# Layer norms by aggregated moments and a GpSimd power, Newton's steps for the head norms alone, and turns written out

## The chip, the cores and the metric

The kernel runs on one core of a Trainium2 chip. A core has five engines that work side by side, each through its own instructions in order: TensorE (PE, matrix products, with its weight loads as PEld), VectorE (DVE), ScalarE (ACT), GpSimd (POOL) and SyncE (SP, which issues DMAs here). They wait for each other on semaphores only. The metric is the device time of one execution in microseconds (us).

## What is computed

Sixteen sequences of 128 tokens with 256 channels each go through two blocks:

```
# block 0: conditioned attention with unit-length heads, then an MLP
x = x + attn(_ln(x) * (scale1 + 1.0) + shift1) * gamma1
h = _gelu_tanh((_ln(x) * (scale2 + 1.0) + shift2) @ Wfc1.T + bfc1)
x = x + (h @ Wfc2.T + bfc2) * gamma2
# inside attn, 16 heads of 16 channels
qn = q / jnp.maximum(jnp.linalg.norm(q, axis=-1, keepdims=True), 1e-12) * sm
kn = k / jnp.maximum(jnp.linalg.norm(k, axis=-1, keepdims=True), 1e-12)
# block 1: a third layer norm, then attention with rotated q and k and a window mask
h = (x - mu) * jax.lax.rsqrt(var + LN_EPS)
h = h * (1.0 + scale[:, None, :]) + shift[:, None, :]
```

Each sequence so needs three layer norms (one row of mean and variance per token, over 256 channels) and 32 head norms per token.

## The kernel before

**Stages and turns.** The work on one sequence is cut into eight stages: A1, A2, A3 (attention of block 0), M1, M2 (its MLP) and C1, C2, C3 (attention of block 1). In turn t, stage s works on sequence t - OFF[s], with OFF from 0 (A1) to 7 (C3), so 23 turns (0 to 22) run the sixteen sequences through, and turns 7 to 15 hold all eight stages. In each turn every engine does its part of each active stage in an order that is written by hand (turn_pe, turn_act, turn_dve, turn_pool, turn_sp). Semaphores count sequences, so an engine can run ahead of another only as far as buffers allow. Turns 8 to 13 run in a loop of two turns per pass whose waits and addresses come from registers; the other turns are written out (function turns). TensorE holds its turns twice, for a mask that hides something and for one that doesn't, and branches once on a flag.

**PSUM.** The six PSUM areas are shared out by the table USES in the order in which PE uses them within a turn. bank_free makes PE wait until the last user of an area has been read.

**One turn on PE:** turn the normalised x of A1 (xn_A) to channels (line 1050, tokens_to_channels), then the attention outputs on_C and on_A (line 1127) and xn_C, xn_M; fc2 (line 1145); the row maxima cmax_C and cmax_A (line 1135, max_to_rows); o_A (line 1119); the q, k, v product of A1 (lines 1171 to 1176); the first half of fc1 (line 1158), and so on to the scores of A and C at the turn's end.

**Norms.** VectorE takes `bn_stats` of x for each of the three norms of the next turn (line 704), and the sums of squares of the 32 heads of A1 (line 710). `variances` (lines 723 to 749) forms the three means and variances from the raw statistics with eight instructions on three columns, puts the variances into `rin` beside the 32 head sums, and `newton` (lines 751 to 766) takes three Newton steps for 1/sqrt on all 35 columns at once. ScalarE then normalises at the end of its turn (`normalize`, line 451): xn_M, xn_A, xn_C for the next turn. VectorE goes on with the heads: head_scales (qsc, line 830), unit_vectors (tmpA, line 837), the rotations of C1, then dup_A (lines 844 and 845), which needs ScalarE's copy of tmpA to f16 (stkA, line 514). After that come tmpC (875), the GELU polynomial z (926), v_C, dup_C (879, 880), the residual of C3 (921), the GELU gate (930, needs ScalarE's tanh, line 539), the score maxima mx_A (887), the divisions on_C and on_A (915), mx_C, and the four small cmax instructions (895, 900).

**GpSimd** subtracts high parts from values (lines 358, 380, 387, 393) and does the residual additions of A and M (368, 375).

## Time and profile before

| | |
|---|---|
| three runs | 495.31, 497.24, 498.27 us (median 497.24) |
| the profiled execution | 493.04 us, of which the span from its first to its last instruction is 491.2 us |
| busy within the span | PE 382.6, PEld 264.7, DVE 348.9, ACT 305.7, POOL 153.5 us |
| mean granted TensorE clock | 0.909 of full speed |

The profile's page gives busy times and groups. The trace behind it can be asked for the instructions of an engine in order of time, each with the idle time before it and what ended that (in brackets); for groups of instructions by line and shape; and for busy time by stretch. An arrow `out<-in` names tiles. A duration reaches into the start of the next instruction: on VectorE the next one starts some 0.08 us before the end of an independent one.

### The profile page before, as it was taken

To read this page: it belongs to the slowest core of one execution; us is meant where nothing else is said; L and a number is where in the kernel's file an instruction comes from. 1 tells how busy PE (TensorE), PEld (TensorE's weight loads), DVE (VectorE), ACT (ScalarE), POOL (GpSimd) and SP (SyncE) were. 2 spreads that over 40 slices of the span, in tenths; PEclk is the share of its full clock that TensorE was granted. 3 is DMA by queue.
4 is the path that set the end of the run, shared out by engine and by line. 5 is a ranking of instruction groups with operands and counts; after the bars stand their busy time and mean duration, and the time that the engine had idled before them with its cause. 6 is when DMAs were issued, how large, how long until landed. Compare 5 with 4: busy or idle time off the path is not lost. (4 is left out here: it accounts for less than half of the span.)

```text
span 491.2 us, 12103 instructions
## 1 busy us (share of the span) xinstructions
PE 382.6 (78%) x4109; PEld 264.7 (54%) x4109; DVE 348.9 (71%) x974; ACT 305.7 (62%) x643; POOL 153.5 (31%) x203
## 2 busy tenths in 40 slices
PE   0277464768787979898898989898989889778655
PEld 0252333446565656666665757576666657455432
DVE  2626759575568697988879797979797876776441
ACT  1012344555757687877879797979797786773332
POOL 2001111133425253444352525344353325322100
PEclk9997677759597999999999999999999999988577
DMA  7931010101010100101010100101010100000000
GB/s 228 372 119 28 22 44 2 45 1 43 1 47 1 45 1 4 55 4 56 4 54 11 44 31 24 53 1 53 3 56 5 55 16 23 33 13 1 13 13 21
DMA packets 14710, 20.21 MB, mean 41 GB/s; under 512 B 3204, under 2 KB 9512, under 8 KB 14408
## 3 DMA queue, kind: packets, MB, share of 16 engines
q1 hardware_dynamic: 12582, 17.17, 10.6%
q10 hardware_dynamic: 2082, 2.44, 1.5%
q8 instruction: 27, 0.44, 0.4%
q14 instruction: 19, 0.16, 0.1%
HBM read 17.18 MB, written 2.16 MB: 39 GB/s over the span
## 5 line engine op out<-in xcount | busy, mean ns | idle before, releaser
L509 ACT ACTIVATE p_all<-scores 128x1024 f32<-128x1024 f32 x64 | 65.4, 1066 | 10.4 <-PE scores L1098 10.4
L380 POOL TENSOR_TENSOR stkA<-tmpA,stkA 128x256 f16<-128x256 f32 x32 | 21.4, 688 | 117.8 <-ACT stkA L514 117.8
L393 POOL TENSOR_TENSOR gl<-z,gh 128x1024 f16<-128x1024 f32 x16 | 34.1, 2131 | 62.3 <-ACT gh L544 58.4
L528 ACT ACTIVATE u<-general,b_fc 128x128 f32<-128x128 f32 x128 | 36.8, 384 | 11.4 <-PE general L1158 11.4
L887 DVE TENSOR_REDUCE mx_A<-scores 128x8 f32<-128x1024 f32 x32 | 37.7, 1220 | 2.8 <-PE scores L1085 1.3
L496 ACT ACTIVATE sq<-general 128x512 f32<-128x512 f32 x16 | 9.6, 597 | 47.4 <-PE general L1173 47.4
L887 DVE TENSOR_REDUCE mx_C<-scores 128x8 f32<-128x1024 f32 x32 | 37.6, 1216 | 0.4 <-PE scores L1085 0.3
L1145 PE MATMUL general<-w_fc2h,gh 128*128 128x256 f16 x128 | 37.0, 289 | 0.9 <-POOL gl L393 0.8
L1145 PE MATMUL general<-w_fc2h,gl 128*128 128x256 f16 x128 | 36.6, 286 | 0.0
L1145 PE MATMUL general<-w_fc2l,gh 128*128 128x256 f16 x128 | 36.5, 285 | 0.0
L1158 PE MATMUL general<-xh_M,w_fc1h 128*128 128x128 f16 x256 | 35.3, 220 | 1.3 <-POOL xl_M L358 0.7
L1158 PE MATMUL general<-xh_M,w_fc1l 128*128 128x128 f16 x256 | 35.2, 219 | 0.0
L1158 PE MATMUL general<-xl_M,w_fc1h 128*128 128x128 f16 x256 | 35.2, 219 | 0.0
L704 DVE BATCH_NORM_STATS2 st<-x_res 128x6 f32<-128x256 f32 (+1 forms) x48 | 20.4, 424 | 20.0 <-POOL x_res L375 20.0
L1200 PE MATMUL general<-p_all,v_A 128*32 128x128 f32 x512 | 19.9, 303 | 16.6 <-DVE tmpA L837 16.6
L387 POOL TENSOR_TENSOR stkC<-tmpC,stkC 128x256 f16<-128x256 f32 (+1 forms) x32 | 20.0, 642 | 39.5 <-ACT stkC L520 39.5
L710 DVE TENSOR_REDUCE rin<-sq 128x32 f32<-128x512 f32 x16 | 11.0, 686 | 24.2 <-ACT sq L496 24.2
L358 POOL TENSOR_TENSOR xl_A<-x_A,xh_A 128x256 f16<-128x256 f32 x16 | 10.7, 669 | 52.1 <-ACT xh_A L468 52.1
L1200 PEld LDWEIGHTS general<-p_all,v_A 128*32 128x32 f32 x512 | 15.1, 120 | 21.2 <-issue 14.5
L539 ACT ACTIVATE s<-z 128x1024 f32<-128x1024 f32 x16 | 17.0, 1063 | 15.1 <-DVE z L926 15.1
L1223 PE MATMUL scores<-idh,stkA 128*128 128x128 f16 x256 | 20.1, 241 | 5.5 <-POOL stkA L380 4.4
L1233 PEld LDWEIGHTS general<-idh,stkC 128*128 128x128 f16 x160 | 9.8, 101 | 25.7 <-POOL stkC L387 25.7
(202 smaller groups left out, 1145.7 us busy)
## 6 DMA issues: line engine op xcount, KB each, us to landing
gb_A<-gamma_rows SPq DMA_DIRECT2D x16, 256.0 KB, 3.3
gb_M<-gamma_rows SPq DMA_DIRECT2D x16, 256.0 KB, 3.5
raw_fc<-in_wfc SPq DMA_DIRECT2D x2, 1024.0 KB, 9.0
out<-x_res SPq DMA_DIRECT2D x16, 128.0 KB, 1.7
x_res<-in_x SPq DMA_DIRECT2D x1, 1792.0 KB, 15.9
p_all<-in_wada SPq DMA_DIRECT2D x4, 256.0 KB, 8.3
p_all<-in_wada SPq DMA_DIRECT2D x2, 512.0 KB, 9.0
raw_qkv<-in_wqkv ACTq DMA_DIRECT2D x1, 768.0 KB, 8.6
```

Source lines behind the costliest of these rows:

```text
L380: pool.tensor_tensor(stkA[:, k, :, 16 + 16 * k:32 + 16 * k], tmpA[:].rearrange("p (k h d) -> p k h d", k=2, d=D)[:, k], stkA[:, k, :, 0:16 ...
L387: pool.tensor_tensor(stkC[:, hs, 16 + 16 * k:32 + 16 * k], heads16(tmpC[:])[:, hs], stkC[:, hs, 0:16], ALU.subtract).then_inc(sems["C", "l ...
L393: pool.tensor_tensor(GLo[:], Z[:], GH[:], ALU.subtract).then_inc(sems["M", "glo"], 1)
L509: act.activation(P[stage][:, k], S[k][:], ACT.Exp).then_inc(sems[stage, f"e{k}"], 1)
L528: ins = act.activation(U[:, k, :], G[:, BANK["fc1" + ab], (k % 4) * 128:(k % 4 + 1) * 128], ACT.Identity, bias=b_fc1[:, k:k + 1], scale=1. ...
L539: act.activation(S2[:], Z[:], ACT.Tanh, scale=GELU_C).then_inc(sems["M", "tanh"], 1)
L704: dve.bn_stats(st[:, "AMC".index(s), :], xrow(b)).then_inc(sems[s, "stats"], 1)
L887: dve.tensor_reduce(m3[:, :, 4 * k:4 * k + 4], S[k][:].rearrange("p r (t q) -> p r t q", q=128), AX.X, ALU.max).then_inc(sems[stage, f"m{k ...
L1145: ins = pe.matmul(G[:, BANK["fc2"], 0:C], g[:, k, :], w[:, k, :], start=(k == 0 and i == 0), stop=(k == NH - 1 and i == 2))
L1158: ins = pe.matmul(G[:, BANK["fc1" + ab], (k % 4) * 128:(k % 4 + 1) * 128], w[:, j, k * 128:(k + 1) * 128], x_[:, j, :], start=(i == 0 and ...
L1200: ins = pe.matmul(G[32 * j:32 * j + 32, BANK["pv_A"], (h // 4) * 128:(h // 4 + 1) * 128], V["A"][:, par, h, :], P["A"][:, t // 4, h % 2, ( ...
L1223: ins = pe.transpose(S[1][:, kq, t * 64:(t + 1) * 64].bitcast(F16), stkA[:, kq, 2 * t:2 * t + 2, :].rearrange("p h w -> p (h w)"), idh[:])
```

## The change

- **Moments.** After each `bn_stats` VectorE runs `bn_aggr` on it, which gives mean and variance of that norm (`moments`, 128x2). The eight small instructions and the one for -mean*root are gone, and so are four memsets at the start.
- **Power.** GpSimd takes each variance, adds epsilon (128x1), and raises it to the power -0.5 (128x1, `inverse_deviation`). It does so for A, C and M of the next turn, in that order, after xl_C and before the subtraction into stkA (line 380 before).
- **Normalising** moves from ScalarE to VectorE, as one `tensor_scalar` 128x256 per norm with two per-partition operands (x - mean) * rstd: xn_A right after tmpA, xn_C and xn_M after the residual of C3 and ahead of the GELU gate.
- **Newton** runs on 32 columns, and only in turns with A1 (before: also in turns 16 to 19).
- **Turns** are all written out, with constants for waits; PE's waits for PSUM areas come from a record of the last user (`take`) in place of the table walk. Who waits for whom there is the same.

```diff
-            def normalize(stage, b):
-
-                k = "AMC".index(stage)
-                wait(act, sems[stage, "xt"], b)
-                act.activation(xn[stage][:], xrow(b), ACT.Identity, bias=nmr[:, k:k + 1], scale=root[:, k:k + 1]
-                               ).then_inc(sems[stage, "xn"], 1)
...
+            def inverse_deviation(stage, b):
+
+                k = "AMC".index(stage)
+                pool.wait_ge(sems[stage, "mom"], b + 1)
+                wait(pool, sems[stage, "xn"], b)
+                pool.tensor_scalar(vpe[:, k:k + 1], moments[:, k, 1:2], EPS1 if stage == "C" else EPS0, None, ALU.add
+                                   ).then_inc(sems[stage, "vpe"], 1)
+                pool.wait_ge(sems[stage, "vpe"], b + 1)
+                pool.tensor_tensor(rstd[:, k:k + 1], vpe[:, k:k + 1], power[:], ALU.pow).then_inc(sems[stage, "rstd"], 1)
...
                 if "C1" in on_:
                     low("C", b["C1"])
+                for stage in ("A1", "C1", "M1"):
+                    if stage in stages(turn + 1):
+                        inverse_deviation(stage[0], turn + 1 - OFF[stage])
                 if "A1" in on_:
                     low_parts_A(b["A1"], 0)
...
-                layer_norm("M", "M1")
-                layer_norm("A", "A1")
-                layer_norm("C", "C1")
...
+                dve.bn_stats(st[:, k, :], xrow(b)).then_inc(sems[s, "stats"], 1)
+                dve.wait_ge(sems[s, "stats"], b + 1)
+                wait(dve, sems[s, "rstd"], b)
+                wait(dve, sems[s, "xn"], b)
+                dve.bn_aggr(moments[:, k, :], st[:, k, :]).then_inc(sems[s, "mom"], 1)
+
+            def normalize(stage, turn):
...
+                dve.wait_ge(sems[s, "rstd"], b + 1)
+                wait(dve, sems[s, "xt"], b)
+                dve.tensor_scalar(xn[s][:], xrow(b), moments[:, k, 0:1], rstd[:, k:k + 1], ALU.subtract, ALU.mult
+                                  ).then_inc(sems[s, "xn"], 1)
...
+            def head_roots(b):
+
+                dve.wait_ge(sems["A", "n2"], b + 1)
+                dve.tensor_scalar(rin[:], rin[:], 1e-24 * WS * WS, None, ALU.max).then_inc(roots_done, 1)
+                dve.wait_ge(roots_done, ROOT_STEPS * b + 1)
+                dve.tensor_scalar(root[:].bitcast(I32), rin[:].bitcast(I32), -0.5, float(RSQRT), ALU.mult, ALU.add
+                                  ).then_inc(roots_done, 1)
+                for k in range(3):
+                    dve.wait_ge(roots_done, ROOT_STEPS * b + 2 + 3 * k)
+                    dve.tensor_tensor(rtmp[:], root[:], root[:], ALU.mult).then_inc(roots_done, 1)
...
-                variances(turn)
-                newton(turn, 0, 8)
-                if "A1" in on_:
+                    head_roots(b["A1"])
                     head_scales(b["A1"])
                     unit_vectors(b["A1"])
+                normalize("A1", turn + 1)
...
                 if "C3" in on_:
                     add_attention(b["C3"])
+                normalize("C1", turn + 1)
+                normalize("M1", turn + 1)
                 if "M1" in on_:
                     gelu_gate(b["M1"])
...
-            with eng.Fori(PEEL, LOOP_END - 1, 2) as t:
-                body(t, PEEL % 2)
-                body(t + 1, (PEEL + 1) % 2)
...
+            for t in range(LAST):
+                body(t)
```

VectorE in a turn with all stages (turn 7), from the gated MLP output to the first Newton step; `st` holds raw statistics, `rin` what the root is taken of. Before:

```order
L937 SCALAR_TENSOR_TENSOR upd_M<-general,gb_M 128x256
L704 BN_STATS st<-x_res 128x6
L937 SCALAR_TENSOR_TENSOR upd_A<-general,gb_A 128x256
L704 BN_STATS st<-x_res 128x6 x2
L710 TENSOR_REDUCE rin<-sq 128x32
L731 TENSOR_TENSOR msum<-st 128x3
L732 TENSOR_TENSOR mdif<-st 128x3
L733 TENSOR_TENSOR msq<-st 128x3
L735 TENSOR_SCALAR mean<-msum 128x3
L736 SCALAR_TENSOR_TENSOR msq<-msq,eps 128x3
L740 TENSOR_SCALAR rin<-rin 128x32
L741 TENSOR_TENSOR mdif<-mdif 128x3
```

The same place of the changed kernel:

```order
L865 SCALAR_TENSOR_TENSOR upd_M<-general,gb_M 128x256
L659 BN_STATS st<-x_res 128x6
L663 BN_AGGR moments<-st 128x2
L865 SCALAR_TENSOR_TENSOR upd_A<-general,gb_A 128x256
L659 BN_STATS st<-x_res 128x6
L663 BN_AGGR moments<-st 128x2
L659 BN_STATS st<-x_res 128x6
L663 BN_AGGR moments<-st 128x2
L680 TENSOR_REDUCE rin<-sq 128x32
L685 TENSOR_SCALAR rin<-rin 128x32
L687 TENSOR_SCALAR root<-rin 128x32
L691 TENSOR_TENSOR rtmp<-root 128x32
```

The three aggregations moved ahead of the head sums, and what stood between those and the root is one instruction.

VectorE later in the same turn, from v_C to the score maxima. Before:

```order
L855 TENSOR_SCALAR v_C<-general 128x4x16
L879 COPY stkC<-stkC 128x16x16
L880 COPY stkC<-stkC 128x4x16
L921 TENSOR_TENSOR x_res<-general,x_res 128x256
L930 SCALAR_TENSOR_TENSOR z<-s,u 128x1024
L887 TENSOR_REDUCE mx_A<-scores 128x2x4 x2
```

The same place of the changed kernel:

```order
L783 TENSOR_SCALAR v_C<-general 128x4x16
L807 COPY stkC<-stkC 128x16x16
L808 COPY stkC<-stkC 128x4x16
L849 TENSOR_TENSOR x_res<-general,x_res 128x256
L673 TENSOR_SCALAR xn_C<-x_res,moments,rstd 128x256
L673 TENSOR_SCALAR xn_M<-x_res,moments,rstd 128x256
L858 SCALAR_TENSOR_TENSOR z<-s,u 128x1024
L815 TENSOR_REDUCE mx_A<-scores 128x2x4 x2
```

Two normalisations now stand between the residual and the gate.

## Rows read from the trace of the kernel before

**Rows 1.** The page's busy times: us, share of the span, instructions.

```profile
PE 382.6 (78%) x4109; PEld 264.7 (54%) x4109; DVE 348.9 (71%) x974; ACT 305.7 (62%) x643; POOL 153.5 (31%) x203
```

**Rows 2.** Busy by turn: stretch, length, PE, PEld, DVE, ACT, POOL, clock, DMA.

```profile
140.80:165.40 24.60, 20.05 (x228) 15.04 (x226) 18.50 (x50) 16.09 (x38) 9.54 (x12) 0.86 0.04 12
...
257.90:280.90 23.00, 20.88 (x256) 14.76 (x253) 19.69 (x53) 18.65 (x42) 9.56 (x12) 1.00 0.08 29
...
350.10:373.10 23.00, 20.87 (x257) 14.81 (x255) 19.28 (x51) 18.72 (x41) 9.56 (x12) 1.00 0.11 31
```

**Rows 3.** Timeline of PE, a loop turn: start, us, engine, line, tiles, [idle before].

```profile
253.53 0.22 PE L1135 MATMUL general<-idh,cmax_C 128*32 128x128 f16 x1 [0.17 <-DVE cmax_C L900]
...
272.73 0.38 PE L1127 MATMUL general<-idf,on_C 128*128 128x128 f32 x2
...
276.62 0.22 PE L1135 MATMUL general<-idh,cmax_C 128*32 128x128 f16 x1
```

**Rows 4.** Timeline of ACT in the same turn.

```profile
258.51 1.14 ACT L528 ACTIVATE u<-general,b_fc 128x128 f32<-128x128 f32 x4 [0.33 <-PE general L1158]
...
263.27 0.68 ACT L514 CAST stkA<-tmpA 128x512 f16<-128x512 f32 x1
...
266.89 1.06 ACT L539 ACTIVATE s<-z 128x1024 f32<-128x1024 f32 x1 [0.67 <-DVE z L926]
```

**Rows 5.** Timeline of DVE in the same turn.

```profile
257.89 0.69 DVE L710 TENSOR_REDUCE rin<-sq 128x32 f32<-128x512 f32 x1 [0.30 <-ACT sq L496]
...
262.00 0.17 DVE L830 TENSOR_TENSOR qsc<-root,sm 128x16 f32<-128x16 f32 x1
...
263.99 0.23 DVE L844 COPY stkA<-stkA 128x256 f16<-128x256 f16 x1
...
267.98 1.23 DVE L930 SCALAR_TENSOR_TENSOR z<-s,u 128x1024 f32<-128x1024 f32 x1
...
271.90 0.43 DVE L915 TENSOR_TENSOR on_C<-general,rcp_C 128x256 f32<-128x256 f32 x1
...
275.82 0.66 DVE L900 SCALAR_TENSOR_TENSOR cmax_C<-mx_C,cmax_C 128x16 f16<-128x16 f32 x1
```

**Rows 6.** DVE by line and form: busy us, mean ns, idle before.

```profile
L704 DVE BATCH_NORM_STATS2 st<-x_res 128x6 f32<-128x256 f32 x30 | 12.7, 424 | 12.6 <-POOL x_res L375 12.6
L758 DVE TENSOR_TENSOR rtmp<-root 128x35 f32<-128x35 f32 x63 | 12.3, 195 | 2.2
...
L678 DVE TENSOR_SCALAR msk_rel<-msk,msk_max 128x128 f32<-128x128 f32 x1 | 0.3, 285 | 0.0
...
L683 DVE TENSOR_SCALAR qb_r<-q_b 1x256 f32<-1x256 f32 x1 | 0.3, 281 | 0.0
```

**Rows 7.** Timelines: ACT in turn 1, PE in turn 4.

```profile
56.45 0.62 ACT L514 CAST stkA<-tmpA 128x512 f16<-128x512 f32 x1 [2.98 <-DVE tmpA L837]
...
130.77 0.66 PE L1050 MATMUL general<-idf,xn_A 128*128 128x128 f32 x2 [0.44 <-ACT xn_A L451]
```

**Rows 8.** Timelines in turn 19: PE, DVE, ACT, PE.

```profile
450.39 0.49 PE L1188 MATMUL general<-w_l1l,xh_C 128*128 128x384 f16 x2
...
452.94 0.56 DVE L868 TENSOR_TENSOR rot<-general,sin_s 128x160 f32<-128x160 f32 x2
...
454.46 0.46 ACT L520 CAST stkC<-tmpC 128x320 f16<-128x320 f32 x1 [1.06 <-DVE tmpC L875]
...
456.27 1.23 PE L1233 MATMUL general<-idh,stkC 128*128 128x128 f16 x10 [1.75 <-DVE x_res L921]
```

**Rows 9.** Timeline of POOL in the loop turn of rows 3 to 5.

```profile
264.03 1.34 POOL L380 TENSOR_TENSOR stkA<-tmpA,stkA 128x256 f16<-128x256 f32 x2 [6.45 <-ACT stkA L514]
...
275.71 0.74 POOL L368 TENSOR_TENSOR xg_M<-x_res,gb_M 128x256 f32<-128x256 f32 x1
```

**Rows 10.** One line's instructions: form, count, min/median/max ns, first and last start.

```profile
L900 DVE SCALAR_TENSOR_TENSOR cmax_C<-mx_C,cmax_C x16: 169/657/661, 157.9 to 476.0; 128x16 f16<-128x16 f32 x16
```

**Rows 11.** Timeline of PE at its first product in turn 0.

```profile
24.98 0.69 PE L1050 MATMUL general<-idf,xn_A 128*128 128x128 f32 x2 [9.52 <-issue]
```

More of the change, by code:

```diff
@@ L259, in at, with turns @@
+        BANK = {use: bank for use, (bank, _) in HOME.items()}
+        def stages(turn):
+            return [s for s, k in OFF.items() if 0 <= turn - k < NB]
+        def turns(body):
+            for t in range(LAST):
+                body(t)
         def at(b):
-            return bass.ds(b, 1) if not isinstance(b, int) else slice(b, b + 1)
+            return slice(b, b + 1)
         def xrow(b):
@@ L751, in newton @@
[L751 to L766 removed]
+                wait(dve, sems["A", "qsc"], 2 * b)
@@ L1045, in later_products, with take @@
                 ins.then_inc(p_pe, 1)
+            held = {}
+            def take(use, batches):
+                bank, steps = HOME[use]
+                for done, n in held.get(bank, ()):
+                    pe.wait_ge(done, n)
+                held[bank] = [(sems[stage, step], b + 1) for stage, b in batches.items() for step in steps.split()]
             def tokens_to_channels(stage, b, bank, col):
@@ L1136, in max_to_rows, with fc2 @@
                              idh[:]).then_inc(sems[s, "ct"], 1)
-            def fc2(b, turn):
+            def fc2(b):
                 pe.wait_ge(sems["M", "glo"], b + 1)
-                if isinstance(b, int) and b == 0:
+                if b == 0:
                     pe.wait_ge(w_split, 6)
-                bank_free(pe, "fc2", turn)
+                take("fc2", {"M": b})
                 for k in range(NH):
@@ L1147, in fc2, with fc1 @@
                 ins.then_inc(sems["M", "fc2"], 1)
-            def fc1(b, turn, half):
+            def fc1(b, half):
                 ab = "ab"[half]
                 pe.wait_ge(sems["M", "xl"], b + 1)
-                if isinstance(b, int) and b == 0:
+                if b == 0:
                     pe.wait_ge(w_split, 4)
-                bank_free(pe, "fc1" + ab, turn)
+                take("fc1" + ab, {"M": b})
                 for k in range(4 * half, 4 * half + 4):
@@ L1257, in turn_pe @@
                 if "M1" in on_ or "C1" in on_:
-                    bank_free(pe, "xt_MC", turn)
+                    take("xt_MC", {s[0]: b[s] for s in ("M1", "C1") if s in on_})
                 if "C1" in on_:
@@ L1265, in turn_pe @@
                 if "M2" in on_:
-                    fc2(b["M2"], turn)
+                    fc2(b["M2"])
                 if "A2" in on_ or "C2" in on_:
-                    bank_free(pe, "ct", turn)
+                    take("ct", {s[0]: b[s] for s in ("A2", "C2") if s in on_})
                 if "C2" in on_:
@@ L1319, in _ @@
             with pe.Else():
-                turns(pe, lambda turn, par: turn_pe(turn, par, False))
+                held.clear()
+                turns(lambda turn: turn_pe(turn, False))
 KT = 8
-ROOT_STEPS = 19
-SM_MIN = 5
-SILU = 8
-MASK_ROW = 13
-QB_PARTS = 19
-CONSTS = 22
-ADA1 = 25
-BV_WIDE = 26
-SLOT_READ = 33
-GAM_ROWS = 37
+ROOT_STEPS = 11
+SM_MIN = 1
+SILU = 4
+MASK_ROW = 9
+QB_PARTS = 15
+CONSTS = 18
+ADA1 = 21
+BV_WIDE = 22
+SLOT_READ = 29
+GAM_ROWS = 33
 def _tables():
```

355 lines of the change are left out of this document (139 added, 216 removed), and 7 rows, old and new, of the table USES.

## The prediction

> **What bounds the kernel now.** I read the busy times first [rows 1]: four engines between 62% and 78%, TensorE the busiest, none full. Then busy time by turn [rows 2]. The reader sees that a full turn takes some 23.0 us, with PE 20.9, DVE 19.7 and ACT 18.7 us busy and the clock at 1.00; nine of 23 turns look so, which makes the full turn the thing to explain. No engine fills it, so a ring of waits through several of them does. The timelines give that ring. PE starts cmax_C at 253.53 after a wait of 0.17 us for DVE, and again at 276.62: 23.09 us [rows 3]. Between them PE does o_A, the q, k, v product and the first half of fc1, and ACT starts on fc1 at 258.51, having waited for PE [rows 4]. ACT is then busy without a gap until stkA, 263.27 to 263.95. DVE starts dup_A on it at 263.99 [rows 5] and is busy without a gap until the cmax instructions, of which cmax_C's last ends at 276.48; PE starts on it at 276.62. PE + ACT + DVE = 5.0 + 5.4 + 12.6 = 23.0. So the ring enters DVE at dup_A, and **everything that DVE does between the head sums and dup_A lies beside it**: the Newton steps fill the time in which ACT works. A second, nearly tight branch leaves DVE at on_C: it ends at 272.33, and PE starts its transpose at 272.73 [rows 3, 5], with 0.4 us to spare, then goes through fc2 to the same cmax.
>
> **Newton without the norms.** From the head sums to qsc DVE now takes 262.00 - (257.89 + 0.69) = 3.42 us [rows 5]. After the change 11 dependent instructions of 195 ns with 35 ns between them (2.2 us of idle over 63) [rows 6] remain: 2.53 us. That is 0.9 us less per turn with A1. In full turns it is worth nothing: dup_A waits for ACT, and ACT for PE. The saved 0.9 us becomes idle time ahead of dup_A, where xn_A (below) takes a part of it. It counts only where ACT waits for tmpA: in turn 1 for 2.98 us [rows 7], and turn 2 has the same row. Turn 1: -0.9; turn 2: -0.9 + 0.34 for an xn_M ahead of its maxima, -0.55. In turn 0 PE is still at products of the setup when tmpA is long done: 0.
>
> **The tail.** Turns 16 to 19 have no A1, yet ran all of Newton ahead of the C rotations. In turn 19 PE has the product for C ready at 450.39 + 0.49 = 450.88, DVE starts rotating only at 452.94, ACT waits 1.06 us for tmpC, and PE 1.75 us for what follows [rows 8]. Rotation may start 2 us earlier; ACT's own work before stkC then ends it, so the gain is ACT's wait, -1.05. In turn 18 the same chain yields some -0.4, by ACT's shorter wait for z there. In turns 16 and 17 ACT is busy until after tmpC: 0 from this.
>
> **Three aggregations.** The trace has no `bn_aggr`. From below I take the smallest VectorE instructions, some 0.15 us, from above `bn_stats` at 0.42 [rows 6], and choose 0.2 as it reads six columns. In a full turn they stand ahead of the head sums, beside DVE's waits for o_A, for GpSimd's residuals and for ACT's squares, of 0.3 us and more [rows 5], and even 3 x 0.42 would only push the head sums, which have the 0.9 us above as cover. Cost 0, up to 0.1 per turn if that cover is spent.
>
> **Normalising on VectorE.** A `tensor_scalar` with per-partition operands over 128 columns takes 285 ns, as long as one with a constant over 256 columns, 281 ns [rows 6]. So at 256 columns the lower end is 0.28 us; the upper end is 0.42, that of a one-column-per-cycle instruction of 256 columns, which 285 at 128 fits. I take 0.42, which means 0.34 until the next one starts. The Trainium skill (VectorE: DVE Perf Modes, The perf-mode tier table) says that `tensor_scalar` on fp32 in SBUF runs at two results per cycle, with no exception for per-partition operands; the 285 ns row speaks against that, and by the page the 0.34 would be 0.2 and the result about 1 us lower. xn_A falls into the idle time ahead of dup_A: 0. xn_C and xn_M stand between the residual and the gate, **on the ring**, where DVE has no gap: the gate starts at 267.98, in the moment in which ACT's tanh ends (266.89 + 1.06 = 267.95) [rows 4, 5]. They push gate, maxima, on_C and mx_C by 0.68 us. Of this on_C has 0.4 to spare, so PE gets on_C 0.28 late. The cmax end moves by less than 0.68 as well: the last cmax_C takes 0.66 us here, where the same form has a minimum of 0.17, since it ends when GpSimd's xg_M ends [rows 5, 9, 10]; coming later it no longer stretches. So a full turn gains **0.25 us, not 0.68**. Turns 6 to 15, ten of them: +2.5. In turns 3 to 5 DVE stands idle ahead of the gate, waiting for tanh, and that hides it: 0. In turns 16 and 17 the gate feeds fc2 through gh and gl: +0.3 together.
>
> **Off ScalarE.** Three activations of 0.6 us leave the end of its turn, where it then waits for PE. PE waited for xn in few turns, as 0.44 us in turn 4 [rows 7]; there on_A is next, which leaves -0.25. In the other turns 0.
>
> **GpSimd's power.** No row has it. Per norm there are two instructions on one column and a semaphore between. They stand in a gap of 6.45 us of GpSimd [rows 9], before the subtraction into stkA which PE needs at once. Three pairs fit if one takes under 2.1 us. Lower bound 0.1 us per instruction; upper bound the 0.73 us of a 128x256 addition [rows 9] for each, so at most 1.5 per pair; I take 0.5. Cost 0. At the start, PE's first product waits for its own instruction stream until 24.98 [rows 11], later than xn_A even with a slow first power: 0.
>
> **Written-out turns.** A loop turn takes 276.62 - 253.53 = 23.09 us [rows 3], the written-out turn 14 takes 23.0 [rows 2]: 0.1 us for each of six, -0.6. SP's queue and the PSUM waits keep their order.
>
> **Sum.** -0.9 - 0.55 - 0.25 - 0.6 - 0.4 - 1.05 + 2.5 + 0.3 = -0.95 us on the profiled 491.2 (with 1.8 around it 493.04). Against the median of 497.24, that is 496.3 us.
>
> **Rivals.** (1) **The normalisations cost their full length** on the ring: if the cmax instructions stretch against GpSimd later too and on_C has no slack, a full turn gains 0.68, ten turns 4.3 us more: 500.6. For it: DVE has no gap from dup_A on; against it: the two slacks above. It decides where more than 0.4 of the 0.68 arrives at PE's cmax. Chance 0.12. (2) **The power is long.** Beyond 2.15 us per pair every us delays stkA's low parts and PE's transposes; at 2.5 us per pair that is 1.05 us in some twelve turns, 509. Chance 0.06. (3) **The clock falls in full turns.** Turn 5 ran at a mean clock of 0.86 and took 24.6 us [rows 2]; a little more idle time on PE could bring such turns: ten at 1.5 us, 511. Against it: PE idles in several short pieces per turn now and holds 1.00. Chance 0.04. (4) **The clock holds earlier**, turns 3 to 5 being shifted: one or two turns by 1.6 us, 493.5. Chance 0.18. (5) **Newton is on the ring after all**, and full turns lose 0.9 less 0.34: by ten turns 7 us less, 489. Against it stands that dup_A waits for ACT in the written-out turns. Chance 0.04. A rule of the Trainium skill (SBUF, SBUF: two separate sides) says that a VectorE instruction with two SBUF inputs and a GpSimd instruction block each other for their whole length; by it the three powers would stretch the Newton steps beside them. The stretched cmax_C agrees with it. Here it would eat the cover of 0.9 us and is one way into rival 1.
>
> **How the numbers follow.** The forecast, 496.3, has 0.56. A measurement here can tell about 0.5%, 2.5 us, from no change. Faster by more than that: rivals 4 and 5 for the most part, 0.2. Slower: rivals 1 to 3, 0.2, as rival 1 stands just beyond the bound and the forecast itself may err by 1 or 2 us. Same: 0.6. The range 493.2 to 501.0 takes in rivals 1 and 4, and the ends of the unknown costs (the normalisations at 0.2 give -1 us, the aggregations +1), and leaves out 2, 3 and 5 with 0.14.
>
> **What would show it.** DVE idle ahead of dup_A of 0.4 us or more, ended by ACT's stkA, shows the Newton step right; no idle there shows it wrong. xn_C and xn_M at 0.42 us, nothing idle between them and the gate, and a full turn of 23.2 to 23.3 us show the ring. A last cmax_C near 0.17 us shows the lost stretch. GpSimd idle ahead of stkA's subtraction shows the power hidden. ACT's wait for tmpC in turn 19 gone shows the tail. A full turn under 23.0 us, or GpSimd busy up to stkA, would make the prediction wrong.

## The result and the profile after

Twenty interleaved runs of each kernel gave 493.92 us for the changed kernel and 495.51 us for the kernel before (medians); the ratio is **0.995, 95% interval 0.9925 to 0.9974**. Ratios and means leave out disturbed runs here and below. Twelve more runs gave 0.9951 (0.9918 to 0.9983). The change makes the kernel faster by some 2.5 us. The forecast was 496.3 us and "no change", a sum of -0.95 us: the time lies in its range (493.2 to 501.0), but some 1.5 us of gain were missed. Of the 2.4 us between 496.3 and 493.92, 1.7 come from the starting point, the median of three runs (497.24), where twenty gave 495.51. The profiled execution has a span of 487.8 us against 491.2.

The page's busy times, to be read against [rows 1]:

```profile
PE 379.4 (78%) x4109; PEld 264.3 (54%) x4109; DVE 343.1 (70%) x843; ACT 281.5 (58%) x595; POOL 191.0 (39%) x300
```

ScalarE lost 24 us of work, GpSimd took on 37.5, and the span moved by 3.4: the busy times do not explain the result. So I cut both traces at PE's cmax transposes (the first row of each turn as in [rows 3]; the first comes in turn 1):

| stretch (us) | before | changed | difference | forecast |
|---|---|---|---|---|
| up to the first cmax | 46.67 | 46.63 | 0.0 | 0 |
| turns 1 and 2 | 40.33 | 39.07 | -1.3 | -1.45 |
| turns 3 to 5 | 74.10 | 73.92 | -0.2 | -0.25 |
| turns 6 to 15 | 230.66 | 232.17 | +1.5 | +1.9 |
| turns 16 and 17 | 37.79 | 37.94 | +0.15 | +0.3 |
| turn 18 | 18.11 | 16.31 | **-1.8** | -0.4 |
| turn 19 | 15.36 | 13.68 | **-1.7** | -1.05 |
| turn 20 to the end | 28.18 | 28.08 | -0.1 | 0 |

Two rows of the table are wrong by more than 0.4 us, turns 18 and 19. Busy time by stretch shows what is special there (stretch, length, PE, granted clock, DMA share, GB/s). Turn 18 before, then changed:

```profile
429.55:447.66 18.11, 15.63 (x146) 0.81 0.03 9
```

```profile
429.73:446.04 16.31, 12.89 (x147) 1.00 0.03 11
```

The clock before was 0.81 of full speed, a mean of stretches at either of its two levels; after, it is the upper level, 2.4 GHz, throughout. The same instructions on PE cost 2.7 us less of busy time.

The full turns went as the sum had it. VectorE from xn_A to cmax in the turn that starts at 252.56 (start, us, engine, line, tiles, [idle before]); compare [rows 5]:

```profile
260.94 0.40 DVE L673 TENSOR_SCALAR xn_A<-x_res,moments,rstd 128x256 f32<-128x256 f32 x1
...
263.02 0.23 DVE L772 COPY stkA<-stkA 128x256 f16<-128x256 f16 x1 [0.82 <-ACT stkA L483]
...
266.98 0.40 DVE L673 TENSOR_SCALAR xn_C<-x_res,moments,rstd 128x256 f32<-128x256 f32 x1
267.30 0.40 DVE L673 TENSOR_SCALAR xn_M<-x_res,moments,rstd 128x256 f32<-128x256 f32 x1
267.62 1.22 DVE L858 SCALAR_TENSOR_TENSOR z<-s,u 128x1024 f32<-128x1024 f32 x1
268.76 2.34 DVE L815 TENSOR_REDUCE mx_A<-scores 128x8 f32<-128x1024 f32 x2
...
275.01 0.66 DVE L828 SCALAR_TENSOR_TENSOR cmax_C<-mx_C,cmax_C 128x16 f16<-128x16 f32 x1
```

DVE idles 0.82 us ahead of dup_A, waiting for ACT: the shorter Newton chain stands beside the ring. xn_C and xn_M fill the place between residual and gate without a gap, and the gate starts 15.06 us after PE's cmax, 0.61 later than before (267.98 - 253.53 = 14.45). But cmax_C still takes 0.66 us; it did not shrink to 0.17. PE in the same turn, and GpSimd:

```profile
271.25 0.40 PE L1001 MATMUL scores<-idb,winb_k 64*128 64x256 bf16 x4 [0.46 <-DVE mx_A L815]
...
275.82 0.22 PE L1072 MATMUL general<-idh,cmax_C 128*32 128x128 f16 x1
```

```profile
256.61 0.22 POOL L328 TENSOR_SCALAR vpe<-moments 128x1 f32<-128x1 f32 x1
256.91 0.56 POOL L331 TENSOR_TENSOR rstd<-vpe,power 128x1 f32<-128x1 f32 x1
...
263.07 1.35 POOL L352 TENSOR_TENSOR stkA<-tmpA,stkA 128x256 f16<-128x256 f32 x2 [3.77 <-ACT stkA L483]
...
274.91 0.73 POOL L340 TENSOR_TENSOR xg_M<-x_res,gb_M 128x256 f32<-128x256 f32 x1
```

PE now waits for mx_A ahead of its second scores of C. The chain from the late gate, read from the order of the rows and tested only at its end (xg held back, below), is mx_A, scores of C, transposes of xn, ACT's x_A, GpSimd's xl_A, xg_A, xg_M; and xg_M, which comes as late as the rest, still runs beside cmax_C, whose length stays. Of the 0.61 us, 0.2 went into a gap that stood ahead of mx_A before (the gate ended at 267.98 + 1.23 = 269.21, its successor can start some 0.08 us before that, and mx_A started at 269.34), 0.1 into PE's transposes of xn and on, which take 1.15 us in place of 1.26 now that xn_C is long ready (before, xn_C's started 0.31 us after on_C's, 273.04 against 272.73), and 0.1 into small gaps that I did not place: 23.26 against 23.03 us for a written-out turn before, 0.23. The rows of cmax_C and xg_M answer to [rows 9, 10].

In turn 19 ScalarE goes into stkC without waiting for tmpC, where [rows 8] had 1.06 us:

```profile
452.06 0.46 ACT L489 CAST stkC<-tmpC 128x320 f16<-128x320 f32 x1
```

### The profile page after: what moved, and what is told of

The parts are those of the page before. It is cut to its first block and busy times, and to the rows that moved or that the text cites. A ratio compares the mean times of both kernels' runs of the same rounds, so it can differ in the third digit from the quotient of the medians.

```text
span 487.8 us, 11642 instructions
## 1 busy us (share of the span) xinstructions
PE 379.4 (78%) x4109; PEld 264.3 (54%) x4109; DVE 343.1 (70%) x843; ACT 281.5 (58%) x595; POOL 191.0 (39%) x300
## 5 line engine op out<-in xcount | busy, mean ns | idle before, releaser
L815 DVE TENSOR_REDUCE mx_A<-scores 128x8 f32<-128x1024 f32 x32 | 37.5, 1213 | 1.6 <-PE scores L1022 1.6
L815 DVE TENSOR_REDUCE mx_C<-scores 128x8 f32<-128x1024 f32 x32 | 37.5, 1214 | 0.0
L430 ACT ACTIVATE x_A<-general,ada 128x128 f32<-128x128 f32 x32 | 12.9, 453 | 40.1 <-PE general L987 40.1
L659 DVE BATCH_NORM_STATS2 st<-x_res 128x6 f32<-128x256 f32 x48 | 20.4, 424 | 17.2 <-POOL x_res L347 16.7
L331 POOL TENSOR_TENSOR rstd<-vpe,power 128x1 f32<-128x1 f32 x48 | 27.4, 570 | 4.0
L1160 PE MATMUL scores<-idh,stkA 128*128 128x128 f16 x256 | 21.2, 249 | 7.2 <-POOL stkA L352 6.1
```

What stands on the lines that cost most here:

```text
L331: pool.tensor_tensor(rstd[:, k:k + 1], vpe[:, k:k + 1], power[:], ALU.pow).then_inc(sems[stage, "rstd"], 1)
L659: dve.bn_stats(st[:, k, :], xrow(b)).then_inc(sems[s, "stats"], 1)
L815: dve.tensor_reduce(m3[:, :, 4 * k:4 * k + 4], S[k][:].rearrange("p r (t q) -> p r t q", q=128), AX.X, ALU.max).then_inc(sems[stage, f"m{k ...
L1160: ins = pe.transpose(S[1][:, kq, t * 64:(t + 1) * 64].bitcast(F16), stkA[:, kq, 2 * t:2 * t + 2, :].rearrange("p h w -> p (h w)"), idh[:])
```

## Experiments

Each kernel is the changed kernel or the kernel before with the edit shown. Ratios are to the kernel before on the same chip, with the 95% interval. Turn lengths come from one profiled execution of each; a full turn repeats within 0.02 us in the changed kernel and within 0.05 in the kernel with the loop. The kernels were timed on several chips, on which the kernel before itself took 494.7 to 496.9 us in the mean, so means from different chips are compared with care.

### Both kernels once more

No edit.

> The changed kernel once more, nothing edited. If turns differ from the first profile as much as the two kernels do, the differences by turn are chance. Full turns: 23.26 us as before, in any theory. Theory 'clock tied to the kernel': turn 3 again takes 28.8 us and turn 18 again runs at a clock of 1.00 and takes 16.3 us. Rival 'clock differs from execution to execution': turns 3 to 5 come out different by 1 us or more at another clock, and then the -3.4 us by profile holds only part that belongs to the change.

> The kernel before once more, nothing edited. If the fall of TensorE's granted clock in turn 18 (18.1 us at 0.81, where four other kernels took 16.3 to 16.7 us at 1.00) belongs to this kernel, it is here again, and turns 1 to 5 come out within 0.1 us of the first profile. If it is a matter of the single execution, turn 18 takes 16.7 us here.

Changed: ratio 0.9951; turn 3 took 28.78 us, turn 5 22.49, turn 18 16.32 at 1.00, each as in the first profile. Before: turn 18 again 18.12 us at 0.81, though its first cmax came 4.35 us later (51.02) and turns 1 to 3 differed by 0.2 to 0.6 us. **The fall of the clock in turn 18 belongs to the kernel**; my bound of 0.1 us for turns 1 to 5 did not hold.

### The parts of the tail

Fifteen dependent small instructions ahead of the rotations, put into the changed kernel; and the Newton steps taken out of the tail of the kernel before.

```diff
+                if 16 <= turn <= 19:
+                    for k in range(15):
+                        dve.wait_ge(roots_done, ROOT_STEPS * NB + 15 * (turn - 16) + k)
+                        dve.tensor_tensor(rtmp[:], root[:], root[:], ALU.mult).then_inc(roots_done, 1)
                 if "C1" in on_:
                     rotate_sin(b["C1"])
```

> The changed kernel with 15 dependent instructions of 32 columns (about 3.4 us) ahead of the C rotations in turns 16 to 19, where the kernel before had its Newton steps; their results are not used. The forecast's sizes: turn 19 takes 1.05 us more and turn 18 0.4 us more, 1.5 us in all. Rival, from the two profiles: 3.5 us more, 1.8 in turn 18 and 1.7 in turn 19, because PE waits longer and TensorE's granted clock in turn 18 falls from 1.00 to about 0.8.

```diff
+                if isinstance(turn, int) and turn >= 16:
+                    return False
                 return any(s in stages(turn + 1) for s in ("A1", "M1", "C1")) or "A1" in stages(turn)
```

> The kernel before without variances and Newton steps in turns 16 to 19 (left out: the third norm's scale of the last sequences is that of an earlier one). It is the tail part of the change alone. By the chain of 15 steps put into the changed kernel, which cost 0.4 us in turn 18 and 0.8 us in turn 19: 1.2 to 1.5 us less than before. Rival 'the chain brings the clock down': turn 18 goes from 18.1 to 16.3 us at a clock of 1.00 and turn 19 from 15.4 to 13.7, 3.5 us less. If turn 18 drops to 16.3 here though the same chain left it at 16.7 in the changed kernel, the chain is one of several things on which the fall hangs.

The chain cost 0.41 us in turn 18 (16.73 at 1.00) and 0.79 in turn 19 (14.47). Turn 19 ran at 1.00 here and at 0.87 in the changed kernel (13.68 us); in the kernel with the norms on ScalarE (below), where it ran at 1.00 without the chain, it took 13.29, so at equal clock the chain cost 1.2. The forecast's 0.4 and 1.05 were about right for the waits. The ratio was 0.9963 (0.9934 to 0.9991). Taken out of the kernel before, it brought turn 18 to 16.32 us at 1.00 and turn 19 to 13.66, 3.5 us together; ratio 0.9946 (0.9922 to 0.997): this part alone, with the loop and the old norms kept, gives as much as the whole change. So the chain is not enough for the fall, and in the kernel before it is needed for it: something else differs, and the turns written out are what is left.

### The turns written out, alone

```diff
-            for t in range(PEEL):
-                body(t, t % 2)
-            if before_loop:
-                before_loop()
-            with eng.Fori(PEEL, LOOP_END - 1, 2) as t:
-                body(t, PEEL % 2)
-                body(t + 1, (PEEL + 1) % 2)
-            for t in range(LOOP_END, LAST):
+            for t in range(LAST):
                 body(t, t % 2)
+                if t == PEEL - 1 and before_loop:
+                    before_loop()
```

> The kernel before with its loop over turns 8 to 13 written out and nothing else changed. Forecast's size: loop turns go from 23.10 to 23.0 us, 0.6 us less in all. Rival: the loop cost nothing, the difference of a loop turn is 0.02 us or less and the total 0. In both the turns outside the loop keep their lengths, the slow stretch of TensorE's clock in turn 18 among them (18.1 us), if the clock is tied to what PE executes; if turn 18 comes out at 16.3 us here, its clock hangs on less than that.

> The kernel before, written out, once more, for its distance to the changed kernel: 0.990 of before in the first timing (0.987 to 0.993), against 0.995 for the changed kernel. Theory 'the layer norm part costs 2 to 3 us on top of the written-out turns': 0.990 again, mean clock 0.917 again. Rival 'the first six executions were lucky': 0.993 to 0.995.

Ratios **0.9898 (0.9866 to 0.9931) and 0.9926 (0.9897 to 0.9954)**: with the old norms, this alone is at least as fast as the whole change. Loop turns take 23.03 us in place of 23.09 to 23.19, 0.5 us for six, as forecast. Turn 18 takes 16.72 us at 1.00 (the row has PE's busy time, clock, DMA share and GB/s) and turn 19 14.22 at 0.87, in the second profile 14.45 at 0.99.

```profile
430.05:446.77 16.72, 13.02 (x147) 1.00 0.03 9
```

From the first cmax to the end the profiles give 444.5 us before, 441.3 written out, 441.2 changed.

### What tips the clock

The two traces of turn 17, loop before and written out, agree row by row to 0.02 us up to one place. VectorE's first root instruction, with the loop:

```profile
415.69 0.18 DVE L748 TENSOR_SCALAR root<-rin 128x35 int32<-128x35 int32 x1 [0.30 <-DVE rin L743]
```

It stands 0.30 us though its input is ready (0.31 in the second profile); written out it doesn't. Everything behind it is late, and PE waits for it. The stall is not the loop's alone: written out, the same instruction stands 0.37 us in turn 15 (at 375.73, and at 380.47 in the second profile), and turn 15 keeps its length of 22.9 us. PE with the loop, then written out:

```profile
422.11 0.72 PE L1233 MATMUL general<-idh,stkC 128*128 128x128 f16 x10 [0.82 <-DVE stkC L880]
...
438.82 1.01 PE L1233 MATMUL general<-idh,stkC 128*128 128x128 f16 x10 [0.99 <-DVE stkC L880]
```

```profile
422.61 0.72 PE L1228 MATMUL general<-idh,stkC 128*128 128x128 f16 x10 [0.60 <-POOL stkC L382]
...
439.33 0.72 PE L1228 MATMUL general<-idh,stkC 128*128 128x128 f16 x10 [0.99 <-DVE stkC L875]
```

After the same wait of 0.99 us in turn 18, ten matmuls take 1.01 us in the one and 0.72 in the other: with the loop the clock has fallen by then. Either the time at which this comes matters, or the 0.22 us of waiting in turn 17. Three kernels, written out: one shifted by half a microsecond in turn 14, two with a pause in turn 17.

```diff
+                if turn == 14:
+                    for k in range(3):
+                        dve.tensor_scalar(spare[:, k, :], xrow(1), 1.0, 1.0, ALU.mult, ALU.add)
                 if "M1" in on_:
                     gelu_gate(b["M1"])
```

> The kernel before, written out, with three VectorE instructions of no use (128x256, 0.32 us apart) between residual and gate in turn 14 alone. Turn 14 takes about 0.55 us more, so that turn 18 starts as late after the first turns as in the kernel before with its loop (382.9 us after PE's first cmax, 382.3 without the shift). Theory 'the fall hangs on when the pauses of PE come': turn 18 again falls to a clock of about 0.8 and 18.1 us, and the whole is 2 to 3 us more than written out alone. Rival 'the loop itself lowers the clock, by what PE does in it': turn 18 stays at 16.7 us and 1.00, and the whole is 0.5 us more than written out alone.

```diff
+                if turn == 17:
+                    dve.tensor_scalar(spare[:, 0:176], xrow(1)[:, 0:176], 1.0, 1.0, ALU.mult, ALU.add)
                 if "C1" in on_:
                     rotate_sin(b["C1"])
```

> The kernel before, written out, with one VectorE instruction of no use (128x176) ahead of the rotations in turn 17 alone, about 0.25 us. In the kernel before VectorE stood still for 0.30 us there, after rin, and PE waited 0.82 us for stkC in place of 0.60; all other waits of PE up to the fall of the clock in turn 18 agree to 0.01 us in the two kernels. Theory 'that wait of 0.2 us tips the clock': turn 17 takes 18.25 us, turn 18 falls to 0.81 and 18.1 us. Rival 'the loop did it in a way that these rows don't show': turn 17 takes 18.25 us and turn 18 stays at 16.7 us and 1.00.

> The kernel before, written out, with two VectorE instructions of no use (128x176) ahead of the rotations in turn 17. One moved the rotations by 0.15 us only and turn 17 by 0.03, since PE then still waited for GpSimd; two should move them by 0.35 to 0.4, turn 17 to about 18.3 us, and PE's wait for stkC from 0.60 to 0.85 us, as in the kernel before with its loop (0.82). Theory 'that wait tips the clock': turn 18 falls to 0.81 and 18.1 us. Rival 'not that wait': turn 18 stays at 16.7 us and 1.00.

The shift: turn 14 took 0.2 us more, not 0.55; the expectation took 0.32 us from one pause instruction to the next, and with two constants the three took 0.68 us in all. So turn 18 began 383.4 us after the first cmax, where the two profiles with the loop have 382.9 and 383.6; it stayed at 16.71 us and 1.00 (ratio 0.9927, 0.9889 to 0.9966). In the other three profiles of written-out kernels up to here, the single pause among them, it began after 379.7 to 382.8 us, at 1.00 too. The single pause moved turn 17 by 0.03 us and told nothing (ratio 0.9927, 0.9888 to 0.9965). The double pause did what the stall does to PE, a wait of 0.82 us, and the clock fell at once, in turn 17 itself:

```profile
426.38 0.91 PE L1232 MATMUL general<-idh,stkC 128*128 128x128 f16 x10 [0.82 <-DVE stkC L876]
```

Up to this row its waits on PE are those of the kernel with the loop; the next products (ou_C) take 1.09 us where the written-out kernel has 0.63. The whole of turn 17:

```profile
415.55:435.45 19.90, 16.98 (x153) 0.83 0.09 23
```

Against the expectation turn 18 then ran at 1.00 and took 16.70 us; turn 19 took 15.27 at 0.79. This profiled execution was one of the longer ones. Over the timed runs the mean clock was 0.905 (7 runs), that of the kernel before on the same chip (0.904), against 0.918 for the written-out kernels without the pause on other chips (38 runs: written out twice, shifted, singly paused) and 0.917 for the written-out kernel with xg held back (below) on the same chip. **A wait of PE longer by 0.22 us in one turn brings the clock down.** What it costs is less sure: in the profile turns 17 to 19 took 51.9 us in place of 49.0 to 49.2. The mean time was 494.3 us against 492.3 on the other chips, but on its own chip the kernel with xg held back took 493.1, of which 1 us is owed to its shorter full turns; there no cost of the pause is shown. The ratio, 0.9977 (0.9936 to 1.0017), leaves room for both. That the fall came one turn earlier than with the loop I can't explain. Why VectorE stands 0.3 to 0.4 us once in each of these kernels, and in which turn, stays open too.

### The place of the normalisations

```diff
                 normalize("A1", turn + 1)
+                early = "A1" in on_
+                if early:
+                    normalize("C1", turn + 1)
+                    normalize("M1", turn + 1)
...
-                normalize("C1", turn + 1)
-                normalize("M1", turn + 1)
+                if not early:
+                    normalize("C1", turn + 1)
+                    normalize("M1", turn + 1)
```

> The changed kernel with xn_C and xn_M right behind xn_A, ahead of the rotations, in turns with A1; DVE does the same work. Theory 'on the ring': between the residual and the gate they push the gate, mx_A and so PE's second scores of C; in the place where DVE idles ahead of dup_A (0.8 us) they cost nothing. A full turn goes from 23.26 back to 23.0 to 23.1 us, ten turns: 1.6 to 2.6 us less than the changed kernel. Rival 'DVE's busy time counts, not its place': a full turn stays at 23.26 us, difference 0. A third way: at 0.64 us they use up the 0.8 us and push dup_A, up to 0.2 us more per turn.

```diff
-                dve.tensor_scalar(xn[s][:], xrow(b), moments[:, k, 0:1], rstd[:, k:k + 1], ALU.subtract, ALU.mult
-                                  ).then_inc(sems[s, "xn"], 1)
+                pool.tensor_scalar(nmr[:, k:k + 1], moments[:, k, 0:1], rstd[:, k:k + 1], -1.0, ALU.mult, ALU.mult
+                                   ).then_inc(sems[stage, "nmr"], 1)
...
+                        act.activation(xn[s][:], xrow(b), ACT.Identity, bias=nmr[:, k:k + 1], scale=rstd[:, k:k + 1]
+                                       ).then_inc(sems[s, "xn"], 1)
```

> The changed kernel with normalising back on ScalarE at the end of its turn, from the same moments and powers; a third GpSimd instruction per norm forms -mean*rstd. Theory 'DVE's place between residual and gate is the cost': a full turn goes back to 23.0 us, ten turns 2.5 us less than the changed kernel, and the turns 3 to 5 keep within 0.3 us. GpSimd's three norms then take 3.6 us of a gap of 6.4: 0. Rival 'relieving ScalarE is what helped': PE waits for xn at the start of turns again, 0.2 to 0.4 us each, and the total is 2 to 4 us more than the changed kernel.

```diff
+                if s != "A" and turn > 0:
+                    dve.tensor_scalar(xn2[s][:], xrow(b), moments[:, k, 0:1], rstd[:, k:k + 1], ALU.subtract, ALU.mult)
                 dve.tensor_scalar(xn[s][:], xrow(b), moments[:, k, 0:1], rstd[:, k:k + 1], ALU.subtract, ALU.mult
```

> The changed kernel with xn_C and xn_M each formed twice between the residual and the gate, the second time into tiles of no use: 0.64 us more there per turn. In the changed kernel mx_A starts right at the gate's end, and PE waits 0.46 us for mx_A ahead of its second scores of C. Theory 'that slack is spent': a full turn goes from 23.26 to 23.9 us, ten turns 6 us more. Rival 'a good part still hides, as 0.64 us cost only 0.2 the first time': 23.45 us, 2 us more in all.

| kernel | full turn, us | ratio |
|---|---|---|
| changed kernel | 23.26 | 0.995 (0.9925 to 0.9974) |
| all three behind tmpA | 22.90 | 0.9924 (0.9893 to 0.9954) |
| on ScalarE | 23.03 | 0.9909 (0.987 to 0.9949) |
| twice (4 runs) | 23.92 | 1.0167 (1.0127 to 1.0208) |

The same work at the other place is 0.36 us per turn cheaper, so the place is the cost, and the second 0.64 us costs 0.66: the slack is used up. The whole gained less than the turns: with all three behind tmpA the mean was 492.9 us against 493.6 for the changed kernel on the same chip, a difference within the scatter. Ahead of dup_A the three fit, with 0.17 us to spare:

```profile
266.54 0.23 DVE L772 COPY stkA<-stkA 128x256 f16<-128x256 f16 x1 [0.17 <-ACT stkA L483]
```

With the norms on ScalarE turns 3 to 5 took 26.31, 23.30 and 24.61 us, as before the change (26.32, 23.30, 24.48), where the changed kernel has 28.79, 22.65 and 22.48: in these profiles the shifts of the clock in these turns come with the normalisations' place, and sum up to little.

### Newton's length, cmax's stretch and the power's cover

```diff
+                for k in range(4):
+                    dve.wait_ge(roots_done, ROOT_STEPS * b + 2 + k)
+                    dve.tensor_tensor(rtmp[:], root[:], root[:], ALU.mult).then_inc(roots_done, 1)
                 for k in range(3):
```

> The changed kernel with four dependent instructions of 32 columns more among the Newton steps: 0.9 us more between the head sums and tmpA. Theory of the forecast (the steps lie beside ACT's work in full turns, where DVE idles 0.82 us ahead of dup_A): a full turn stays within 0.15 us of 23.26; turns 1 and 2, where ACT waits for tmpA, take 0.9 and about 0.5 us more, as before the change. Rival 'Newton is on the ring': every turn with A1 takes 0.9 us more, 14 us in all.

This kernel and that with longer powers below have one profiled execution each and no ratio. A full turn took 23.26 us, not a hundredth more; turn 1 19.11 (0.8 more), turn 2 20.87 (0.1 more, at a clock of 0.81 in place of 0.58). Newton is off the ring.

```diff
+                last = "A" if "A1" in stages(turn - 1) else "C"
+                if "M2" in on_ and last + "1" in stages(turn - 1):
+                    pool.wait_ge(sems[last, "cl"], turn - 1 - OFF[last + "1"] + 1)
                 if "A3" in on_:
                     with_bias("A", b["A3"])
```

> The changed kernel with GpSimd's xg_A and xg_M held back until the cmax instructions are through; they then lie in GpSimd's 1.5 us of idle time ahead of xl_M. The forecast took the length of cmax_C (0.66 us beside xg_M, 0.17 alone) as slack of the full turn. Theory 'PE is ready no earlier': cmax_C falls to 0.17 us, PE starts the transposes of cmax when fc2 ends, as now, and a full turn stays at 23.2 to 23.26 us. Rival 'cmax_C is the last to be ready': a full turn of 22.8 us, 4 us less in all. The residuals may come up to 0.3 us later, which PE does not wait for.

cmax_C fell to 0.17 us (the second row is the one for which PE waits next, cmax_A):

```profile
277.04 0.17 DVE L831 SCALAR_TENSOR_TENSOR cmax_C<-mx_C,cmax_C 128x16 f16<-128x16 f32 x1
277.16 0.18 DVE L831 SCALAR_TENSOR_TENSOR cmax_A<-mx_A,cmax_A 128x16 f16<-128x16 f32 x1
```

PE started on it at 277.77, when fc2 was through, and a full turn took 23.12 us, 0.14 less: both theories hold in part, cmax was the last by 0.14 us, PE's own work next. Ratio 0.9934 (0.99 to 0.9968).

```diff
+                for i in range(3 if b > 0 else 0):
+                    pool.tensor_tensor(waste[:, 3 * k + i:3 * k + i + 1], vpe[:, k:k + 1], power[:], ALU.pow)
                 pool.tensor_tensor(rstd[:, k:k + 1], vpe[:, k:k + 1], power[:], ALU.pow)
```

> The changed kernel with three more powers per norm on GpSimd, into a tile of no use, ahead of the one that counts: 1.7 us more per norm, 5.1 us more per turn, where GpSimd idles 3.77 us ahead of stkA. It tests the cover that the forecast gave the power and the price beyond it. Theory: 1.3 us do not fit; stkA's low parts and all behind them come that much later, and a full turn takes 24.2 to 24.6 us; xn_A comes later too but into idle time or 1 us past it. Rival 'GpSimd's idle time is not the limit, the chain to xn_A is': xn_A's power ends 3.4 us later, after tmpA, and DVE stands ahead of xn_A in program order, so that the rotations and dup_A wait as well; then the full turn grows by less than 1 us, or not at all if A's power still ends before tmpA does.

GpSimd reached stkA without idle time, and PE waited for it:

```profile
268.36 1.91 POOL L355 TENSOR_TENSOR stkA<-tmpA,stkA 128x256 f16<-128x256 f32 x2
```

```profile
270.33 1.07 PE L1163 MATMUL scores<-idh,stkA 128*128 128x128 f16 x16 [1.77 <-POOL stkA L355]
```

That is 11.6 us after PE's cmax, 1.1 later than in the changed kernel (10.5), but the full turn took 23.75, 0.5 more. The cover is as forecast, the price beyond it less than half.

### Candidates

All written out: a mixture (for turns 7 to 16 all three norms behind tmpA and GpSimd's xg held back; elsewhere on ScalarE); the mixture with products of no use in TensorE's waits; and the old norms with xg held back.

```diff
+FULL = range(7, 17)
...
+                if turn in FULL:
+                    pool.wait_ge(sems["A", "cl"], turn)
                 if "A3" in on_:
                     with_bias("A", b["A3"])
```

> A candidate from the runs so far: the changed kernel; in turns 7 to 16 VectorE normalises all three right behind tmpA (full turn 22.90 us) and GpSimd's xg instructions are held until after cmax (0.14 us less per turn); for the other turns ScalarE normalises at the end of its turn (turns 1 to 5 took 112.3 us so, 113.0 in the changed kernel). Full turns 22.8 to 22.9 us, 1.5 to 2.5 us less than with ScalarE's normalising throughout, which took 491.3 us: 489 to 490. Rival: the clock in turns 1 to 5 and from 18 on comes out otherwise and hides it, 491 to 493 us; the full turns still show 22.9.

```diff
+            def filler(dst, n):
+                for _ in range(n):
+                    pe.matmul(dst, idh[:], w_qkv[0][:, 0, 0:512], start=True, stop=True, skip_group_check=True)
...
+                if b in (0, 1):
+                    filler(S[1][:, 0, :], 10)
```

> The mixed candidate with matrix products of no use (f16, 512 columns) where TensorE waits: ten ahead of the sums of A in turns 1 and 2, four ahead of the transposes of stkA in turns 3 to 5, three ahead of the sums of C in turns 17 on. Theory 'the low clock of turns 1 to 5 and of the tail comes from TensorE's pauses': the clock in turns 1 to 5 rises from 0.58 to 0.86 towards 1.00 and these turns get 5 to 15 us shorter in all, mean clock 0.94 or more. Rival 'too few of the pauses are filled': the clock stays, and the fillers, slow themselves, cost up to 3 us.

```diff
+                if 7 <= turn <= 16:
+                    pool.wait_ge(sems["A", "cl"], turn)
```

> The kernel before, written out, with GpSimd's xg_A and xg_M held back until the cmax instructions are through, in turns 7 to 16; norms as in the kernel before. Holding them back took 0.14 us off a full turn of the changed kernel. Theory 'the stretched cmax_C is on the ring here too': full turns go from 23.03 to 22.9 us, ten turns 1.3 us less than written out alone, with its clock (0.917), 490 to 491.5 us. Rival 'ScalarE's normalising sets the end of the full turn here': 23.0 us and no gain.

| | full turn | mean clock, timed runs | ratio |
|---|---|---|---|
| mixture | 22.92 | 0.910 | 0.9902 (0.9862 to 0.9942) |
| with fillers | 22.92 | 0.934 | 0.9919 (0.9878 to 0.996) |
| old norms, xg held back | 22.93 | 0.917 | 0.9972 (0.994 to 1.0003) |

The fillers did lift the clock, in turn 1 from 0.61 to 0.80 and in turn 2 from 0.58 to 0.75, and the time did not follow: turn 1 took 18.43 us against 18.45, and turns 1 to 5 together 115.2 against 114.9. In turn 1 PE waits for VectorE's chain (4.43 us for tmpA in turns 1 and 2 of the changed kernel), so a faster PE waits longer. The third candidate has the shorter full turn, yet its ratio is no better than written out alone. Single runs of one kernel lie up to 6 to 10 us apart, and a gain of 1 us drowns in that; but the profiles also show where it went. From turn 20 to the end the mixture took 30.8 us at a mean clock of 0.70 and the third candidate 29.4 at 0.68, where both profiles of written out alone have 28.0 at 0.74. The kernel with all three norms behind tmpA has 30.9 there, the changed kernel 28.1. So what the full turns won was lost at the end, by the clock; what decides the clock there is open. No version is shown to be better than the turns written out alone; the mixture, the norms on ScalarE and written out alone, all near 0.990 to 0.993, can't be told apart.

## Why the prediction was wrong

**The sum failed in the tail, and in the term for the written-out turns, by the same omission: TensorE's clock.** For the tail the prediction had "-0.4" in turn 18 and "-1.05" in turn 19. The waits were of that size, 0.4 and 0.8 to 1.2 us by the chain put back in. But the profile shows -1.8 and -1.7, 3.5 us in place of 1.45, since without the chain turn 18 runs at 1.00 in place of 0.81; the kernel before without Newton in the tail, and with its loop, shows the same 3.5. For the written-out turns the prediction had "0.1 us for each of six, -0.6". The six turns gave 0.5 us, as said. Written out alone, though, the kernel took 3.0 to 5.6 us less than the kernel before timed beside it (four timings, two of them with a small shift or pause), and turns 18 and 19 give 1.4 and 1.1 us of that in the profile, by the clock. The two gains overlap: either edit alone lifts the clock in turn 18, and together they lift it once. The prediction considered the clock in full turns (rival 3) and in turns 3 to 5 (rival 4), and for turns 18 and 19 took the lengths as they stood, though their clock of 0.8 was to be seen in the profile. It should have asked what a removed wait does to a turn that runs at a lowered clock. A double pause showed the reverse. That the time came near rival 4's 493.5 us is luck: rival 4 had the clock in turns 3 to 5, and these gave 0.2 us in all.

**The rest of the change gave nothing that can be shown.** The changed kernel took 2.4 and 3.3 us less than the kernel before timed beside it (28 runs), the written-out kernels with the old norms 3.7 in the mean (38 runs). The difference, 0.9 us, has a standard error of 0.6. The forecast for the rest was -0.35, two standard errors away: a cost is likelier than a gain, but neither is shown. In one profiled execution of each the two are level, 441.2 and 441.3 us from the first cmax on.

Point by point:
- *Newton without the norms*: right. Idle ahead of dup_A, 0.82 us; four steps more cost full turns nothing. Turn 1 -0.9 (said -0.9), turn 2 -0.4 (said -0.55). The agreement in these two owes something to luck, as the clock moved too: 0.68 to 0.59 in turn 1 and 0.74 to 0.58 in turn 2, which with the norms on ScalarE took 19.83 us at 0.76.
- *The tail*: see above; ACT's wait for tmpC in turn 19 is gone. The clock was missing.
- *Three aggregations*: right, 0.18 us each, and no cost seen.
- *Normalising on VectorE*: size about right, 0.40 us each, 0.32 apart; a full turn +0.23 against the written-out 23.03 (said +0.25). **The reason was wrong**: cmax_C kept its 0.66 us, with xg_M as late as itself, and on_C's slack was not what counted, but mx_A's. So that the turn came out as said is luck. The slack lay in a gap ahead of mx_A and in xn_C's transposes. The Trainium skill (VectorE: DVE Perf Modes, The perf-mode tier table) has two results per cycle for `tensor_scalar` on fp32 in SBUF; the 0.40 us of 48 such instructions speak against it for two per-partition operands, as the 285 ns row had: with two constants the same 128x256 took 277 to 281 ns, three times in the shifted kernel.
- *Off ScalarE*: turn 4 gave -0.65 (said -0.25), turn 3 +2.5 and turn 5 -2.0, both by the clock, neither forecast; rival 4 had the mechanism and, with turn 3 against it, not the result.
- *GpSimd's power*: cost right, 0. The pair takes 0.85 us or a little more, not 0.5. Rival 2's price of one us per us was too high: 1.1 us late cost 0.5. The rule of the Trainium skill on shared access (SBUF, SBUF: two separate sides) would have the powers stretch the Newton steps beside them; the trace disagrees, the steps took 0.19 us with a power running and without. For cmax_C beside the 128x256 additions it holds: 0.66 and, with these moved, 0.17.
- *Rival 1* and *rival 5* fell: 0.23 of the 0.64 us, and nothing from Newton. Rival 5's price was also added wrongly: ten turns at 0.9 less 0.34 are 5.6 us, not 7.

## What to carry to other kernels

Where a profile shows a turn at a lowered TensorE clock, its length is no constant: ask of each edit, a loop written out too, whether it shortens or lengthens a wait of TensorE just ahead of the fall, and put both lengths into the range. A small instruction moved to another engine is priced by the place at which it lands in the ring, and by the slack there, once; a second one of the same size pays in full. Time a multi-part change part by part: here the part that was thought to be packaging gave as much alone as the whole, and so did the tail, and the two do not add up.

## What the hardware showed

- A wait of PE longer by 0.22 us (0.82 against 0.60) in turn 17 tipped the clock to its lower level (0.83 in that turn, 19.90 in place of 18.05 us); a shift of the same waits in time by 1 us and more did not.
- A higher clock need not be a shorter time: mean clock 0.934 with fillers against 0.910 without, and 491.5 against 491.3 us.
- The start scatters between executions of one kernel: PE's first cmax came at 46.67 and at 51.02 us in the kernel before, 47.75 and 51.99 written out. In the later one VectorE waits 3.46 us for a product of the setup in place of 0.64. That is up to 4.4 of the 6 to 10 us by which single runs differ.
- VectorE takes 0.40 us for a `tensor_scalar` 128x256 with two per-partition operands and 0.28 us with two constants.
- GpSimd takes 0.57 us for a power of one column and 0.22 us for an addition to one; VectorE's aggregation of one norm takes 0.18 us.
